# Decayed graph sums with a layer norm: first pair counted beside the scales, one left-over block for both chains, sums turned in their own banks

### Which function is being tuned?

```python
# x (8192, 64), adj (8192, 8192) float32: random links (p = 0.00195312), made symmetric, with the diagonal
support = x @ weight                       # (8192, 64)
mask = (adj != 0).astype(support.dtype)
rank = jnp.cumsum(mask, axis=1)
deg = rank[:, -1:]
k = jnp.minimum(deg, 100.0)
pos = rank - (deg - k)
w = mask * jnp.where(pos > 0, 0.5 ** (k - pos), 0.0)   # the last neighbour of a row weighs 1, the one before 1/2, ...
y = x + (w @ support + bias)
out = (y - mean(y)) / sqrt(var(y) + 1e-5)  # over the 64 features
```

### Which lines change?

The first pair of slab 0 is counted before the scales are found; the support of five of eight banks is kept in SBUF so that the count banks are free. x comes in one load ahead of the adjacency, weight and bias on ScalarE's queue. The left-over block of a slab is one block of 128 rows that holds both chains (64 rows each), counted once and weighed once. The sums are copied half by ScalarE (the half with bias) and half by VectorE (with x added from `acc`), and turned with a matmul that adds the two halves, into the `acc` bank itself. The additions of the first pairs of a slab are put off until the turned sums are taken. The lead of the masks is 4, 3, 2, 1 pairs in the four slabs (before 6, 4, 2, 1), the weights have 6 buffers (before 4), and the masks are made in the order of the loads. A pair's carried rows of both chains are still saved in one transfer. The result is stored from `y`.

```diff
-    AHEAD = [6, 4, 2, 1]
+    AHEAD = [4, 3, 2, 1]
-    X_LOAD, X_MASK = 6, 12
-    WTS = 4
-    ADD_X, TURN = 2, (3, 4)
-    NORM_FIRST, NORM_LAST = (6, 8), (8, 10)
+    X_LOAD, X_MASK = 20, 28
+    WTS = 6
+    TAKE, NORM_FIRST, NORM_LAST = 2, (4, 6), (6, 8)
...
+        masks_made = [(i + k, c) for c, i, pairs in units for k in range(pairs)]
         def compared_by(i):
-            return min(STEPS, i + AHEAD[min(i // PAIRS, SLABS - 1)])
+            j = min(STEPS, i + AHEAD[min(i // PAIRS, SLABS - 1)]) - 1
+            return max(masks_made.index((j, c)) for c in CS) + 1
...
-            sp.dma_start(x_cols[0:D, :], x_columns[:, 0:HALF]).then_inc(cols_loaded[0], 16)
+            sp.dma_start(x_cols[:, :], x_columns.rearrange("d (h n) -> h d n", n=HALF))\
+              .then_inc(cols_loaded, 16)
...
@@ scalar
-            act.dma_start(x_cols[D:P, :], x_columns[:, HALF:N]).then_inc(cols_loaded[1], 16)
+            for s in range(KEPT):
+                act.wait_ge(sup_summed, s + 1)
+                act.activation(kept[s], prep_bank[s], ACT.Copy).then_inc(step_kept, 1)
+            def weigh_left(slab):
+                act.wait_ge(left_counted, slab + 1)
+                act.activation(wts_left[:, :].bitcast(u16), count[0][:, :], ACT.Relu,
+                               bias=shift[:, 1:2], scale=float(OWN)).then_inc(left_weighed, 1)
             def copy_sums(slab, c):
-                if slab > 0:
-                    act.wait_ge(turns_made[c], slab)
-                act.activation(sums[c][:, :], acc[c][:, :], ACT.Identity, bias=bias_sb[:, 0:1],
-                               scale=scales[:, 1:2]).then_inc(sums_copied[c], 1)
+                of = bias_rows(c)
+                act.activation(sums[c][of, :], acc[c][of, :], ACT.Identity, bias=bias_sb[of, 0:1],
+                               scale=scales[of, 1:2]).then_inc(sums_copied[c], 1)
...
@@ vector
             def add_x(slab, c):
-                dve.wait_ge(sums_copied[c], slab + 1)
-                dve.tensor_tensor(sums[c][rows, :], sums[c][rows, :], x_cols[rows, cols], ALU.add)\
+                dve.wait_ge(summed[c], slab + 1)
+                dve.scalar_tensor_tensor(out=sums[c][of, :], in0=acc[c][of, :], scalar=scales[of, 1:2],
+                                         in1=x_cols[of, column:column + ROWS], op0=ALU.mult, op1=ALU.add)\
             def take_turned(slab, c):
-                dve.tensor_reduce(y[c][:, :, :],
-                                  count[c][:, :].rearrange("p (t s d) -> p t d s", s=PARTS, d=D), AX.X, ALU.add)\
+                dve.tensor_copy(y[c][:, :, :], acc[c][:, 0:BANK].rearrange("p (t d) -> p t d", d=D))\
...
+            compare_upto(2)
+            for s in range(4):
+                find_largest(s)
+            compare_upto(4)
+            carry(0)
+            for s in range(4, PREPS):
                 find_largest(s)
             find_largest_left()
             find_scales()
+            carry(1)
+            take_scales()
+            compare_upto(6)
+            for s in range(PREPS):
                 lower(s)
+            for c in CS:
+                lower_left(c)
...
@@ tensor
-                for h in range(HALVES):
-                    mm(counts[h], count_left[c][:, :], left[slab % X_BUFFERS][:, h * BANK:(h + 1) * BANK],
-                       start=True, stop=False)
-                    now = mm(counts[h], count_rows[:, :], rows[slab % X_BUFFERS][:, c, h * BANK:(h + 1) * BANK],
-                             start=False, stop=True)
+                for h, counts in enumerate(halves_of(count[0])):
+                    mm(counts, count_left[:, :], left[:, h * BANK:(h + 1) * BANK], start=True, stop=False)
+                for h, counts in enumerate(halves_of(count[0])):
+                    now = mm(counts, count_rows[:, :], rows[slab % 2][:, h * BANK:(h + 1) * BANK],
+                             start=False, stop=True)
+            def add_up(b, i, c):
+                if b == LO and n == 0 and slab > 0:
+                    pe.wait_ge(norm_steps[c], (slab - 1) * NORM + TURNED)
             def turn_sums(slab, c):
+                pe.wait_ge(sums_copied[c], slab + 1)
                 pe.wait_ge(norm_steps[c], slab * NORM + ADDED)
                 for t in range(TILES):
-                    now = nc.tensor.transpose(count[c][:, t * P:(t + 1) * P], sums[c][:, t * P:(t + 1) * P],
-                                              ident[:, :])
+                    now = mm(acc[c][:, t * D:(t + 1) * D], sums[c][:, t * P:(t + 1) * P], both_parts[:, :],
+                             start=True, stop=True)
+            def added_after(b, i):
+                n = i % PAIRS
+                if b == LO:
+                    if n == 0:
+                        return [(HI, i - 1)] if i > 0 else []
+                    return [] if n == 1 else [(LO, i - 2), (HI, i - 2)] if n == 2 else [(HI, i - 1)]
+                return [] if n < 2 else [(LO, i - 1), (HI, i - 1), (LO, i)] if n == 2 else [(LO, i)]
+            for b, i in rounds:
+                if b == OVER:
+                    count_left_over(i)
+                    continue
+                for c in chains_of(b, i):
+                    count_pair(b, i, c)
+                    for of in added_after(b, i):
+                        add_up(*of, c)
+                if (b, i) == (LO, 0):
+                    pe.wait_ge(largest_found, 1)
+                    nc.tensor.transpose(turned, largest_row[:, :], ident[:, :]).then_inc(turned_made, 1)
+                if (b, i) == (HI, 0):
+                    pe.wait_ge(scale_steps, PREPS + 5)
+                    mm(spread_scales[:, 0:2], ones_f[:, :], exponent[:, 2:4], start=True, stop=True)
+                    mm(spread_scales[:, 2:3], but_last[:, :], exponent[:, 2:3], start=True, stop=True)\
+                        .then_inc(scales_spread, 1)
+                if i > 1 and i % PAIRS == 1:
+                    for c in CS:
+                        (add_up_left if b == LO else turn_sums)(i // PAIRS - 1, c)
```

More of the change, by code:

```diff
@@ L85, in bass_decayed_graph_layernorm @@
         mask = [sb(f"mask{i}", [P, 2, CHAINS, ROWS], bf16) for i in range(MASKS)]
-        left_adj = sb("left_adj", [P, ROWS], fp32)
-        left = [sb(f"left{i}", [P, ROWS], bf16) for i in range(X_BUFFERS)]
-        rows = [sb(f"rows{i}", [P, CHAINS, ROWS], bf16) for i in range(X_BUFFERS)]
+        left = sb("left", [P, ROWS], bf16)
+        rows = [sb(f"rows{i}", [P, ROWS], bf16) for i in range(2)]
         wts = [sb(f"wts{i}", [P, CHAINS, ROWS], bf16) for i in range(WTS)]
+        wts_left = sb("wts_left", [P, ROWS], bf16)
         x_cols = sb("x_cols", [P, HALF], fp32)
-        x_left = sb("x_left", [P, LEFT], fp32)
+        x_left = sb("x_left", [P, CHAINS, LEFT], fp32)
         w_sb = sb("w_sb", [P, D], fp32)
@@ L117, in bass_decayed_graph_layernorm @@
         minus_half = sb("minus_half", [P, TILES], fp32)
-        result = [sb(f"result{c}", [P, TILES, D], fp32) for c in CS]
+        left_adj = sums[1]
         count = [pb(f"count{c}", [P, ROWS], fp32) for c in CS]
@@ L122, in bass_decayed_graph_layernorm @@
         prep_bank = [t[:, h * BANK:(h + 1) * BANK] for t in count + acc for h in range(HALVES)]
-        turned, spread_scales = count[0][0:1, 0:P], count[0][:, P:P + 3]
-        left_bank = count[0][0:LEFT, 2 * P:2 * P + D]
+        kept = [t[:, h * BANK:(h + 1) * BANK] for t in sums for h in range(HALVES)]
+        kept.append(y[0][:, :, :].rearrange("p t d -> p (t d)"))
+        left_bank, turned, spread_scales = acc[0][:, 0:D], acc[0][0:1, P:2 * P], acc[0][:, 2 * P:2 * P + 3]
         prep_steps = [(quarter, b) for first in (0, 1) for b in (LO, HI) for quarter in (first, first + 2)]
@@ L171, in bass_decayed_graph_layernorm, with number, chains_of @@
         stored_last = [sem(f"stored_last{c}") for c in CS]
-        evictions = []
+        def number(b, i):
+            return 2 * i + (b == HI)
+        rounds = []
         for i in range(STEPS):
-            evictions += [(LO, i), (HI, i)]
+            rounds += [(LO, i), (HI, i)]
             if i > 0 and i % PAIRS == 0:
[L179 to L199, removed]
+                rounds.append((OVER, i // PAIRS - 1))
+        rounds.append((OVER, SLABS - 1))
+        def chains_of(b, i):
+            return (1, 0) if b == LO and i > 1 and i % PAIRS == 1 else (0, 1)
         units = [(c, i, TWO) for i in range(0, STEPS - TWO, TWO) for c in CS]
@@ L301, in _ @@
-            pool.wait_ge(consts_made, CONSTS)
[L302 to L310, removed]
@@ L314, in _ @@
-            pool.wait_ge(x_left_made, 2)
+            pool.affine_select(out=start[:, :], in_=start[:, :], compare_op=ALU.not_equal, fill=float(START),
+                               base=1 - P, pattern=[[0, 1]], channel_multiplier=1).then_inc(consts_made, 1)
+            pool.memset(sup_left[:, :, :, :], 0.0).then_inc(consts_made, 1)
+            for t in rows:
+                pool.memset(t[:, :], 0.0).then_inc(rows_cleared, 1)
```

(173 more changed lines are left out.)

279 lines of the change are left out of this document (118 added, 161 removed).

### What does the profiler show before the change?

The page is one execution under the profiler, slowest core; times in us unless marked ns, Lnnn a source line. Parts: engine busy times, 40 slices in busy tenths (PEclk is TensorE's granted clock), DMA queues, the critical chain, the costliest instruction groups (busy, mean ns, idle before and its releaser), DMA issues. The chain is left out here.

```text
span 741.0 us, 8141 instructions
## 1 busy us (share of the span) xinstructions
PE 631.9 (85%) x2753; PEld 253.9 (34%) x2807; DVE 525.5 (71%) x584; ACT 567.9 (77%) x539; POOL 149.4 (20%) x186
## 2 busy tenths in 40 slices
PE   2527999999988888999998888999988889999993
PEld 2502333333333333433333333333333333333332
DVE  0875767777756787776756688777776698777756
ACT  1125888888887777888888778898889678888892
POOL 4101011100111152221211142222211142222111
PEclk9999999999999999999999999999999999999997
DMA  8989999999997799999987799999998999999930
GB/s 255 424 326 427 422 428 412 420 428 423 426 322 274 320 382 415 402 429 424 428 365 255 297 399 400 429 427 425 425 422 326 348 346 399 427 426 424 410 120 28
DMA packets 25048, 275.82 MB, mean 372 GB/s; under 512 B 7088, under 2 KB 7088, under 8 KB 8240
## 3 DMA queue, kind: packets, MB, share of 16 engines
q1 hardware_dynamic: 20352, 272.15, 90.1%
q0 software_dynamic: 4576, 2.11, 1.0%
q10 hardware_dynamic: 80, 1.05, 0.6%
HBM read 272.66 MB, written 2.10 MB: 371 GB/s over the span
## 5 line engine op out<-in xcount | busy, mean ns | idle before, releaser
L397 ACT ACTIVATE wts<-count,shift 128x1024 uint16<-128x1024 f32 x520 | 552.6, 1113 | 126.8 <-PE count L635 117.4
L427 DVE TENSOR_SCALAR mask<-adj_ring 128x2048 bf16<-128x2048 f32 x256 | 308.9, 1236 | 110.1 <-DMA adj_ring<-in_adj_blocks 61.7
L664 PE MATMUL acc<-wts,support 128*128 128x512 bf16 x1005 | 301.0, 382 | 5.3 <-ACT sums L406 4.3
L364 POOL DMA_DIRECT2D rows<-mask x128 | 115.6, 903 | 533.2 <-DVE mask L452 526.2
L452 DVE TENSOR_TENSOR mask<-mask,wts 32x2048 bf16<-32x2048 bf16 x124 | 151.5, 1222 | 85.3 <-ACT wts L397 82.6
L635 PE MATMUL count<-mask,count_all 128*128 128x512 bf16 x501 | 152.9, 385 | 54.1 <-DVE mask L452 53.5
L631 PE MATMUL count<-mask,count_lo 128*128 128x512 bf16 x504 | 153.6, 385 | 10.1 <-issue 4.6
L635 PE MATMUL count<-mask,count_hi 128*128 128x512 bf16 x498 | 151.8, 384 | 4.8 <-ACT wts L397 3.0
L664 PEld LDWEIGHTS acc<-wts,support 128*128 128x128 f16 x1024 | 100.7, 99 | 128.0 <-ACT sums L406 5.8
L635 PEld LDWEIGHTS count<-mask,count_all 128*128 128x128 bf16 x512 | 45.6, 98 | 130.0 <-DVE mask L452 94.4
L631 PEld LDWEIGHTS count<-mask,count_lo 128*128 128x128 bf16 x512 | 40.0, 98 | 96.3 <-ACT wts L397 54.3
(11 more groups left out here) (77 smaller groups left out, 109.8 us busy)
## 6 DMA issues: line engine op xcount, KB each, us to landing
adj_ring<-in_adj_blocks SPq DMA_DIRECT2D x126, 2048.0 KB, 11.8
adj_ring<-in_adj_blocks SPq DMA_DIRECT2D x4, 1024.0 KB, 7.6
left_adj<-in_adj_blocks SPq DMA_DIRECT2D x32, 64.0 KB, 7.2
rows<-mask POOLq DMA_DIRECT2D x128, 4.0 KB, 6.0
out<-result POOLq DMA_DIRECT2D x6, 256.0 KB, 8.0
x_cols<-in_x_columns ACTq DMA_DIRECT2D x1, 1024.0 KB, 7.7
x_cols<-in_x_columns SPq DMA_DIRECT2D x1, 1024.0 KB, 11.5
out<-result SPq DMA_DIRECT2D x2, 256.0 KB, 2.0
```

The lines of the kernel that those rows point to most:

```text
L364: pool.dma_start(rows[slab % X_BUFFERS][n:n + 1, :, :], mask[i % MASKS][P - 1:P, HI, :, :]).then_inc(row_saved[i % MASKS], 16)
L397: act.activation(wts[e % WTS][:, c, :].bitcast(u16), count[c][:, :], ACT.Relu, bias=shift[:, 0:1], scale=float(OWN)).then_inc(wts_ready[c], 1)
L427: dve.tensor_scalar(mask[j][:, :, c, :], adj_ring[u % UNITS][:, 2 * k:2 * k + 2, :], 0.0, None, ALU.not_equal).then_inc(mask_ready[c], 1)
L664: now = mm(sums_of[h], sup.rearrange("p s d -> p (s d)"), wts[e % WTS][:, c, h * BANK:(h + 1) * BANK], start=first, stop=last, skip_group_ ...
```

### How fast was the old version?

| | before |
|---|---|
| median of 3 runs | 744.69 us (741.93 to 745.07) |
| the profiled execution, own time | 743.12 us |
| its span | 741.0 us |
| TensorE matmuls busy | 631.9 us (85%) |
| VectorE busy | 525.5 us (71%) |
| ScalarE busy | 567.9 us (77%) |
| GpSimd busy | 149.4 us (20%) |
| DMA | 275.82 MB, mean 372 GB/s |
| mean granted TensorE clock | 0.986 of full speed |

### Did it help?

Change in run time: +3.0%.

The changed kernel takes 766.25 us (median of 4 runs, 763.22 to 768.79) against 743.95 us before; the ratio is 1.030 (95% interval 1.026 to 1.035). It is slower by 22 us, where 702 us were forecast. The profiled execution took 763.22 us, its span is 761.4 us.

The account below looks back on a forecast made before the run. Mid-slab the adjacency stream at 425 to 430 GB/s was taken as the bound, at slab changes the counting chain; savings of 31 (slab changes) + 6 (start) + 4 (tail) = 41 us gave 702 us, range 682 to 724.

Parts of the forecast that it names:

- 31 us less at the three changes of slab: Slab changes: left-over block counted once, turning in the acc banks; stream loss 18 us in all instead of 49.
- 6 at the start: Start: first count runs during the scales and compares free the ring sooner; 6 of the 12 us lost come back.
- 4 in the tail: Tail: added half beside copied half, one eviction gone, taking of turned sums shorter; 4 us saved.
- the transform no longer waits for x until 13.80: Start: the transform was to be freed of its wait for x, within the 6 us to be regained there.
- forecast after: Stream loss predicted for the changed kernel; at each slab change 5 + 7 - 6 = 6 us.
- 5 us of lead: Each slab change: masks' lead falls by 1 pair, about 4.9 us of unneeded stream, where it fell by 2, 2 and 1.
- 7 us by which the carries fall behind: Each slab change: disturbance of the carries put at 7 us instead of 14 over six carries.
- 6 us that the ring hides: Each slab change: the ring hides about 6 us, from pause plus lead 24, 24, 19 against losses 18, 18, 13.
- 28 us after the last masks: Tail of the kernel before: 28 us after the last masks, counted as stream lost in the 741 us span.
- The taking: Tail: taking the turned sums for 1024 columns falls from 1.23 us to about 0.7, part of the 4 us.
- The rival: Slab changes: TensorE stands at deferred additions; each costs 20 us, not 14, time about 755 us; chance of slower 0.03.

### Why was the prediction wrong, and where it was right?

**The main cause.** I forecast 702 us: 31 us less at the three changes of slab, 6 at the start and 4 in the tail, and nothing for the new form of the x load. The kernel became slower, 766.3 us, because of that load. The change loads x, 2 MB, in one request whose source has an axis of length 2 outermost. Two of the 16 DMA engines carry it, at 52 to 54 GB/s (busy share of the 16 engines 0.12 to 0.13), and x is there at 60.0 us instead of 13.8. With that one load cut into its two halves (64 features outermost in each), and all else of the change kept, the kernel took 719.2 us instead of 766.3; this kernel is called "x by halves" below. With only that load put into the kernel before, it took 789.6 us instead of 742.2. With x cut into two requests by columns, each still with an axis of 2 outermost, it took 765.0 us. So the load costs 47 us and the rest of the change gains 23 us (719.2 against 742.2), and the difference is what the kernel is slower by: 24 us against the 742.2 measured beside these runs, 22 us against the 743.95 measured beside the changed kernel.

The Trainium skill, page "DMA: Bandwidth & Descriptors", section "Rules for kernel authors", says that the number of engines of a transfer is set by the slowest axis of its two sides, and that "an outermost dim of size c < 16" confines it to at most c engines. By that rule these are two engines, and the trace agrees with its 0.12 to 0.13 of 16.

**Why late x costs the adjacency too.** The first adjacency load, asked for right behind x at 1.51 us, was there only at 64.8 us. While it was under way with x (10 to 40 us) the stream moved 175 to 223 GB/s, and then, until 60 us, only the two engines moved anything. That fits loads of 16 shares, two of which stand behind x in the same queue. An estimate from the rows bears it out twice. Until 60 us 9.6 MB had been moved; x (2.1 MB) and 14 of 16 shares of the four adjacency loads that the ring holds are 9.4 MB. And from 60.0 to 64.8 us the stream still moved only 55 GB/s, at a share of 0.13: that is 0.26 MB, which is 2 of 16 shares of one load of 2.1 MB. What this does not explain is the pace from 10 to 30 us: all engines were busy (share 1.01 and 1.02) and moved 223 and 221 GB/s, about half of the full stream. The kernel before shows the same from 5 to 10 us, while its x loads were under way (1.00, 203 GB/s). No run separates the reason. In slices of the page the stream lost 54 us in the first five slices (232, 210, 54, 176 and 260 GB/s against 427), and 12 us in the start before.

**The step that failed: "the transform no longer waits for x until 13.80".** The forecast took the new x load as a gain, a part of the 6 us at the start, and had no term for what its form costs. The transform (the support's matmuls on x) waited until 60.03 us instead, and the term left out was 47 us. I took one load, first in its queue, to be earlier, and counted requests and bytes, not the shape of the request. Even with x at full rate it would have gained nothing: with x by halves x was there at 13.8 us, just as before (GpSimd's wait for x ended at 13.77 us, TensorE's at 13.86).

**The new order at the start helped, by less than forecast.** I forecast 6 us from counting the first pair beside the scales. With x by halves, the carry of pair 8 comes 68.0 us after x, and came 81.6 us after it; in the first slices the stream loses 7.5 us instead of 12.0. The new order moves one thing back: six compares (6.90 us) stand ahead of the third pair's carry at 49.65 us. So the carries of pairs 0 and 1 come 23 and 27 us earlier than before, and then TensorE stands 6.12 us for that third carry. The stream also loses 2.4 us in the seventh slice of that kernel (370 GB/s), where it lost 0.7 before, so the start gave some 3 us.

**The slab changes gained 22 us and not 31.** A slab change costs stream because the masks' lead over the counting shrinks there, and because the carries, the steps that hand the running count to the next pair, fall behind. These are the losses of the stream, from the slices of each page against 427 GB/s, and what the prediction had:

| us lost by the stream | before | forecast after | x by halves | changed kernel |
|---|---|---|---|---|
| start | 12.0 | 6 | 7.5 | 53.6 |
| slab change 1 | 18.3 | 6 | 6.7 | 8.5 |
| slab change 2 | 18.2 | 6 | 13.8 | 12.7 |
| slab change 3 | 12.5 | 6 | 6.4 | 6.5 |
| last two slices | 30.6 | 27 | 29.8 | 30.0 |

The page of the kernel with x by halves is of its fastest execution (715.76 us), so its column adds up to a gain of 27 us, where the medians differ by 23.

The page of the kernel with x by halves, the row that its column is worked out from (slices of 17.85 us):

```profile
GB/s 247 427 424 423 426 423 370 427 425 426 424 425 357 389 417 413 399 425 424 426 424 368 333 336 399 370 429 423 427 425 422 341 415 432 425 384 427 416 112 30
```

Changes 1 and 3 came out near the 6 us that were forecast, in part by luck. Change 2, 13.8 us, is the term that was mis-sized.

The sum per slab change was 5 us of lead, plus 7 us by which the carries fall behind, less 6 us that the ring hides. The 7 us were 14 in the kernel before, by my reading, and the 6 us were worked out with them. I counted the 14 from the carry of pair 32, which waits for no weights and comes 1.15 us after that of pair 31:

```profile
211.05 1.22 DVE L452 TENSOR_TENSOR mask<-mask,wts 32x2048 bf16<-32x2048 bf16 x1
```

Counted from this row to the carry at 253.70 us, seven carries took 42.65 us, 10.9 more than 7 x 4.54. Against a loss of 18.3 us and a lead worth 9.8 that leaves 2 to 3 us hidden by the ring, not 6. With x by halves seven carries took 39.1 us at the first change (7.4 more) and 42.8 at the second (11.1 more). So the 7 us came true at the first and third change, but as a saving of 3.5 us and not of 7, and nothing was saved at the second. With 2 to 3 us hidden the same sum would have given 9 to 10 us per change; that 6.7 and 6.4 were measured means that the ring hid some 6 us there (and 2 us at the second change), and why it hid more than before stays open.

**Why the second change stays slow.** The masks are made in the order of the loads, which brings compares by turns as three and one between two carries. The lead in the slab that begins there is 2, even, and that puts the three on the even pairs, where the program also has the taking of the turned sums (pair 2) and the layer norm (pairs 4, 6 and 8). With the leads of 3 and 1 at the other two changes these pairs have one compare. VectorE with x by halves at the second change (L463 is a carry, L442 a compare, L550 a step of the layer norm):

```profile
402.29 1.22 DVE L463 TENSOR_TENSOR mask<-mask,wts 32x2048 bf16<-32x2048 bf16 x1 [1.98 <-ACT wts L392]
403.54 3.50 DVE L442 TENSOR_SCALAR mask<-adj_ring 128x2048 bf16<-128x2048 f32 x3
406.95 0.68 DVE L550 TENSOR_TENSOR y<-y,moments 128x512 f32<-128x512 f32 x1
...
410.30 1.22 DVE L463 TENSOR_TENSOR mask<-mask,wts 32x2048 bf16<-32x2048 bf16 x1
...
416.46 1.22 DVE L463 TENSOR_TENSOR mask<-mask,wts 32x2048 bf16<-32x2048 bf16 x1 [3.68 <-ACT wts L392]
```

and around the same carries at the first change:

```profile
237.32 1.22 DVE L463 TENSOR_TENSOR mask<-mask,wts 32x2048 bf16<-32x2048 bf16 x1
238.57 1.23 DVE L442 TENSOR_SCALAR mask<-adj_ring 128x2048 bf16<-128x2048 f32 x1
239.71 0.69 DVE L550 TENSOR_TENSOR y<-y,moments 128x512 f32<-128x512 f32 x1
...
243.06 1.22 DVE L463 TENSOR_TENSOR mask<-mask,wts 32x2048 bf16<-32x2048 bf16 x1
...
247.84 1.22 DVE L463 TENSOR_TENSOR mask<-mask,wts 32x2048 bf16<-32x2048 bf16 x1
```

From the carry at 402.29 to that at 410.30 us VectorE does not stand and takes 8.0 us; the same two are 5.7 us apart at the first change. From the carry of pair 31, 63 or 95 over eleven carries it takes 59.0, 67.6 and 59.1 us at the three changes, where it took 64.0, 64.0 and 65.1 before: 5 and 6 us saved at the first and third change, and 3.6 lost at the second. That is read from the rows and the code; no run had an odd lead in that slab. One part was tried: with only the taking of the turned sums put ahead of the three compares, TensorE no longer stood 1.64 us at the first addition of the slab, seven carries took 1.8 us less, and the kernel took 717.8 us, not to be told from 719.2.

The new turning is also dearer on TensorE: 3.79 us in one piece for both chains, where it was two pieces of 1.09 us:

```profile
235.43 1.09 PE L675 MATMUL count<-ident,sums 128*128 128x128 f32 x8
...
244.40 1.09 PE L675 MATMUL count<-ident,sums 128*128 128x128 f32 x8 [0.92 <-ACT wts L397]
```

**The tail.** I forecast 4 us less. From the last carry to the end it is 23.6 us and was 25.3: 1.8 us less by the unrounded times, in the changed kernel and with x by halves alike. In the kernel with x by columns it was 24.9 us, at a granted clock of 0.62 from 749 to 759 us, against 0.88 from 700 to 710 us with x by halves. That fits the clock as the reason why it gained less; no run separates it. (The tail that I had put at 28 us after the last masks was 26.3 us.) The taking did fall from 1.23 to 0.69 us, but the turning ahead of it rose from 3.45 to 3.76 us.

**The rival.** The one way to slower that I named was TensorE standing at the deferred additions until VectorE has taken the turned sums, for 6 us more at each slab change. It does stand there, for 1.64 us at one change of three, not for 6 more at each. That was not what made the kernel slower.

### What carries over to other kernels?

Before merging two loads into one, look at the outermost axis of both sides of the merged request: a merge that puts an axis of 2 in front turned a load that was there at 13.8 us into one that was there at 60 us. In a profile the sign is a small, steady DMA share while everything waits; here 0.12 to 0.13, 2 of 16. And when a forecast adds small gains over a whole program, each new request in the diff deserves a price of its own, since a single one may outweigh them all.

### What did the runs show of the hardware that I had not expected?

- A transfer with an outermost axis of 2 moved 52 to 54 GB/s, in one request of 2 MB or in two of 1 MB; with 64 outermost, the same bytes in the same queue were there at 13.8 us.
- It also held up full-width loads issued behind it in the same queue: the first compare waited for adjacency until 64.8 us, and with x by halves until 18.5 us.
- While x was under way all engines were busy and yet moved only about half of the full stream: 223 GB/s at a share of 1.01 in the changed kernel, 203 GB/s at 1.00 in the kernel before. What sets this pace stays open.
- In the new start TensorE's granted clock falls. The rows with x by halves (stretch, its length, busy times of TensorE, its weight loads, VectorE, ScalarE and GpSimd, then the granted clock, the DMA share and GB/s):

```profile
20.00:30.00 10.00, 9.78 (x80) 8.78 (x80) 9.14 (x14) 1.91 (x4) 2.45 (x6) 1.00 1.01 425
30.00:40.00 10.00, 5.39 (x22) 1.96 (x20) 7.55 (x13) 9.25 (x14) 1.24 (x1) 0.92 1.02 432
40.00:50.00 10.00, 3.08 (x6) 0.40 (x6) 9.91 (x13) 4.58 (x5) 0.00 (x0) 0.50 1.00 419
```

  0.50 is the lower level of 1.2 GHz. It fell while TensorE stood for 5.47 us, from 36.1 to 41.5 us (0.81 from 36 to 40 us), and it was back at 1.00 from 60 us on. Two 128x512 matmuls took 1.03 us at that level and 0.59 us after. But two such matmuls also took 1.06 us at 29.04 us, where the clock reads 1.00, so not every slow pair is told by the clock of its row. What this costs here was not measured by itself.
